# GpSimd's order in an SSD step: the low part of the next x weights, then a round's diagonal parts

**Trace summary.** One profiled execution on the slowest core, in us unless ns is written; L12 is line 12 of the kernel. 1 busy time (PEld: TensorE's weight loads), 2 busy tenths in 40 slices (PEclk: granted clock), 3 DMA queues, 4 the chain that ended last, 5 costly groups with the idle time before them and its releaser, 6 DMA issues. The chain is left out here.

```text
span 406.8 us, 6646 instructions; the slowest of 8 cores (403.8 to 406.8 us)
## 1 busy us (share of the span) xinstructions
PE 349.2 (86%) x2298; PEld 271.9 (67%) x2298; DVE 265.6 (65%) x618; ACT 237.0 (58%) x544; POOL 185.7 (46%) x170
## 2 busy tenths in 40 slices
PE   6957877799999289696988979899999789999994
PEld 5642322378788157485867978788797578978673
DVE  1479999958544528999786787765347884523312
ACT  2596775504202077747579768777736679982221
POOL 0049999806511135794966867674214431000000
PEclk9896999999955569899999989999989999999999
DMA  6489700006940064521683964754009860000000
GB/s 152 146 209 264 281 0 0 0 2 167 314 165 3 0 132 125 138 52 53 94 153 111 175 93 102 121 136 81 1 2 264 244 133 2 1 2 2 0 0 14
DMA packets 28022, 40.04 MB, mean 98 GB/s; under 512 B 16092, under 2 KB 18044, under 8 KB 26877
## 3 DMA queue, kind: packets, MB, share of 16 engines
q1 hardware_dynamic: 27989, 39.62, 39.4%
HBM read 37.83 MB, written 0.21 MB: 94 GB/s over the span
## 5 line engine op out<-in xcount | busy, mean ns | idle before, releaser
L1946 DVE SCALAR_TENSOR_TENSOR s_acc<-psum,s_conv,s_acc 128x255 f32<-128x255 f32 (+2 forms) x96 | 38.8, 473 | 13.9 <-ACT s_acc L1760 13.6
L417 POOL TENSOR_TENSOR m_drive<-m_dtu,m_b_all 128x1024 f32<-128x1024 f32 x15 | 36.2, 2422 | 24.5 <-DMA m_b_all<-m_bc_dram 24.5
L162 POOL TENSOR_TENSOR rstd<-rstd,root_power 128x2 f32<-128x2 f32 (+1 forms) x7 | 4.5, 638 | 87.3 <-DVE rstd L149 87.3
L547 PE MATMUL psum<-m_read,ident 128*128 128x512 f32 x64 | 33.2, 646 | 12.7 <-DVE m_read L697 12.7
L686 DVE TENSOR_TENSOR_SCAN m_state<-psum,m_drive 128x1024 f32<-128x1024 f32 x16 | 36.5, 2280 | 0.0
L1690 PE MATMUL psum<-s_ring_out,s_yg 128*128 128x256 f32 x128 | 31.3, 388 | 3.5 <-DVE s_yg L2001 3.5
L613 ACT ACTIVATE psum<-m_dt,m_a 128x255 f32<-128x255 f32 x64 | 26.6, 462 | 13.1 <-DVE m_state L686 13.1
L547 PEld LDWEIGHTS psum<-m_read,ident 128*128 128x128 f32 x64 | 11.4, 197 | 27.3 <-DVE m_read L697 18.5
L1690 PEld LDWEIGHTS psum<-s_ring_out,s_yg 128*128 128x128 f32 x128 | 23.6, 192 | 7.0 <-issue 4.3
L1608 PE MATMUL psum<-x_feat,s_ring_in 128*128 128x256 f32 x96 | 24.4, 399 | 0.0
L1897 POOL TENSOR_TENSOR s_sq_sum<-s_sq_sum,s_sq 128x512 f32<-128x512 f32 x15 | 20.8, 1387 | 7.7 <-ACT s_sq L1814 7.6
(11 more groups left out here) (390 smaller groups left out, 1082.0 us busy)
## 6 DMA issues: line engine op xcount, KB each, us to landing
s_ring_in<-in_s_w_in SPq DMA_DIRECT2D x32, 256.0 KB, 4.8
x_w_gu<-in_x_w_gu SPq DMA_DIRECT2D x1, 4224.0 KB
s_ring_out<-in_s_w_out SPq DMA_DIRECT2D x16, 256.0 KB, 5.2
x_w_dn<-in_x_w_dn SPq DMA_DIRECT2D x1, 2112.0 KB
f_d_w<-in_f_d_w SPq DMA_DIRECT2D x2, 1024.0 KB, 11.3
m_b_all<-m_bc_dram SPq DMA_DIRECT2D x4, 512.0 KB, 7.6
s_w_bc<-in_s_w_bc SPq DMA_DIRECT2D x1, 2048.0 KB, 11.6
a_w_q<-in_a_w_q SPq DMA_DIRECT2D x1, 2048.0 KB, 18.1
```

Of the source, the lines that this page charges most:

```text
L417: return eng.tensor_tensor(drive[:, n % SLOTS, :, :], dtu[:, :, :], b_all[:, n, :].unsqueeze(1).broadcast_to([P, MC, TOK]), ALU.mult)
L547: mm = pe.matmul(psum[:, Y + h, :], sh.ident[:, :], read[:, n % 2, part, :].rearrange("p m n -> p (m n)"), start=False, stop=n == MS - 1, ...
L1946: ins = v.scalar_tensor_tensor(out=dst[:, f, back:SEQ], in0=bank(b)[:, f, 0:SEQ - back], scalar=k.conv[:, row, SK - 1 - back:SK - back], i ...
```

**Timings so far.**

| | us |
|---|---|
| time, median of 3 runs | 408.85 (407.67 to 410.58) |
| the profiled execution: its time | 408.53 |
| the profiled execution: span of the slowest core | 406.8 |
| spans of all cores | 403.8 to 406.8 |
| TensorE (PE) busy | 349.2 (86%) |
| VectorE (DVE) busy | 265.6 (65%) |
| ScalarE (ACT) busy | 237.0 (58%) |
| GpSimd (POOL) busy | 185.7 (46%) |

**Reference program.**

```python
proj = input_states @ in_proj_w.T            # x, gate (z), B, C and dt
h_BC = silu(conv(h_BC) + conv_b)             # a causal convolution of 4 taps
dt2 = softplus(dt + dt_bias)
A_cum = cumsum(A * dt2)                      # inside a chunk of 32 tokens
Gm = einsum('bcihn,bcjhn->bcijh', C_c, B_c)  # scores inside a chunk
M = Gm * exp(_segsum(A_c))
Yd = einsum('bcijh,bcjhp->bcihp', M, hid_c)
...                                          # Yoff: the same tokens, with their decay to the chunk's end
y = (Yd + Yoff + D_res).reshape(b, s, INTER)
yg = y * silu(gate)
normed = norm_w * (yg * rsqrt(mean(yg * yg) + EPS))
return normed @ out_proj_w.T
```

**Change tried.** In GpSimd's list for a step, the low part of the next step's x weights now stands ahead of `combine`. Nothing is added or taken away.

```diff
@@ -1897,10 +1897,10 @@
             def step(i, exists):
+                if is_split(i + 1):
+                    make_w_lo(pool, i + 1, 0)
                 for r in at(i, STEPS):
                     combine(r)
-                if is_split(i + 1):
-                    make_w_lo(pool, i + 1, 0)
                 if exists(2) and i - 2 < NPAIR - 1:
                     add_squares(i - 2)
                 for r in at(i, 2 * STEPS - 1):
```

**Forecast.** TensorE, busiest in the SSD pipeline, waits mostly for x's low part (5.2 us); most returns at z. Gains of 0 (steps 7, 11), 1.4 (step 9) and 0.2 us (step 13) sum to 1.6 us: 407.3 us, range 405.0 to 409.8.

**Outcome.** New time over old: 1.0062, so slower.

The changed kernel is slower by 0.62%: the ratio of its time to that of the kernel before is 1.0062, with a 95% interval of 1.0041 to 1.0083. With 408.62 us before (the median of its 22 runs) that is 411.2 us, 2.5 us more. In some executions, 12 of the 22 of the changed kernel and its profiled one among them, cores of one or both dies run at a lower clock and take longer, so the ratios, the rows and all other times here are of executions, or of single cores, without that. The ten such times of the changed kernel are 410.27 to 413.91 us. The rows of its profile are of core 0, whose span is 408.0 us against 406.8 us before; the spans of its six usable cores are 406.0 to 408.4 us against 403.8 to 406.8 us.

A forecast was written before the change was run, and what follows sets the result against it.

The forecast's parts named there:

- Step 7 gains nothing: SSD pipeline, step 7: TensorE's 1.18 us wait for x goes, but z begins at 222.65 in either order; gain 0.
- Step 11 like step 7, no gain: SSD pipeline, step 11: taken to go the same way as step 7, so gain 0.
- Step 9 gains 1.4 us: Step 9: z's low part ends at 239.36; TensorE began z at about 240.76, x products at half clock; gain 1.4 us.
- Step 13 gains 0.2 us: SSD pipeline, step 13: removing the wait for the low part of x gives about 0.2 us.
- The combined parts come later at no cost: GpSimd's combined parts come up to 4 us later, but TensorE reads them over 10 us after that; no cost.
- The other side: Gathered gap before z (about 1.6 us, steps 7, 9, 11) drops clock to 0.50; three falls, 412 us; over 1% slower: 0.05.

**Why the prediction was wrong.**

The forecast was 407.3 us, 1.6 us less than before, by this sum: steps 7 and 11 gain nothing, step 9 gains 1.4 us, step 13 gains 0.2 us. Measured was 411.2 us (a ratio of 1.0062), outside its range and on the other side of before. The main cause: in the new order GpSimd waits 3.73 us for the high part of x before it combines at all, and that pushes GpSimd's `combine` onto VectorE's low part of z for steps 7 and 11. That part took 1.56 us instead of 0.69 us, TensorE's idle time ahead of z grew to 2.03 us, and behind it the granted clock fell to 0.50 in step 7. With `combine` alone held back until z's low part was done, the SSD pipeline took 81.7 us from the block products of step 4 to those of step 15, against 85.1 us in the changed kernel and 83.9 us before, and the whole 406.2 to 406.8 us.

- **Step 7 gains nothing: the step that failed.** The prediction put it that z "begins at 222.65 in either order", since its chain through ScalarE and VectorE doesn't shorten. It doesn't shorten, but it got longer, because the prediction moved GpSimd's operations in time and never asked what they would come to lie beside. The stretch that holds step 7's projections took 11.13 us instead of 8.60 us: 0.9 us for z's late low part and 1.6 us for the clock. With eight products of ones in that gap, matmuls that only keep TensorE busy, the clock stayed up and it took 9.47 us; with the contention taken away, 8.60 us, which is the "no gain" that was forecast.
- **Why the low part of z is slow beside GpSimd.** With GpSimd idle it takes 0.69 us, beside the last operation of `combine` (L1891) 1.56 us; GpSimd's next operation in turn takes 1.75 us where it takes 1.28 us alone. Held back until the low part is made, L1891 leaves it at 0.69 us. VectorE's product with a PSUM operand (L2001) took 0.68 us beside that next operation of GpSimd, and 0.68 us before the change with GpSimd idle. The Trainium skill (SBUF — State Buffer, "SBUF: two separate sides") says that VectorE and GpSimd share a pair of ports as an exclusive lock, which a VectorE operation with two SBUF inputs and a GpSimd operation that reads SBUF take in turn. The trace agrees: L1891, which began first, ended at 222.64 by its row, and the low part at 223.18, only 0.54 us later, while the product with a PSUM operand lost nothing. That 0.54 us is less than 0.69 us, so the low part didn't stand still for quite all of that time. The price could be read from the trace before, where the low part of z for step 13 ran beside GpSimd and took 1.82 us:

```profile
268.40 1.27 POOL L1527 TENSOR_TENSOR s_w_x<-s_ring_in,s_w_x 128x512 fp32r<-128x512 f32 x1
269.63 1.28 POOL L1897 TENSOR_TENSOR s_sq_sum<-s_sq_sum,s_sq 128x512 f32<-128x512 f32 x1
269.63 1.82 DVE L1527 TENSOR_TENSOR s_w_z<-s_ring_in,s_w_z 128x512 fp32r<-128x512 f32 x1 [1.70 <-ACT s_w_z L1791]
```

- **Step 11 like step 7, no gain: wrong by the same term.** It lost 0.86 us (9.48 us against 8.62 us): the low part of z took 1.56 us there too, and no fall followed.
- **Step 9 gains 1.4 us, as no idle time slows its x products: right in kind.** It won 2.31 us, of which the next step gave 0.67 us back, 1.64 us in all. The forecast had no term for the next step, and 1.64 us lies near 1.4 us in part by that. Of the 2.31 us, 1.58 us were the fall of the clock that no longer came: with the low part ahead in steps 6 and 10 alone, TensorE still waited 2.06 us in step 9, but at full clock, and the stretch took 8.82 us instead of 10.40 us.
- **Step 13 gains 0.2 us: too small.** It won 0.55 us (7.07 to 6.52 us). Here the collision was there before and the new order eased it: the low part of z went from 1.82 us to 1.36 us.
- **The combined parts come later at no cost: right.** No wait of TensorE for `s_mat` is among its waits between 200 and 290 us, and with the low part ahead in steps 8 and 12 alone, where `combine` is late as well, the pipeline took 81.7 us.
- **The other side was named, with its price.** The prediction's strongest way to a slower kernel was a fall of the clock behind the gathered gap, 1.7 us a time. It costs 1.6 us, but came once on each core and not three times, and the gap was 2.03 us, not 1.6 us: it takes the contention to make it that long. With contention removed the gathered gap is 1.16 us and no clock falls behind it. That the 412 us of this other side lie near the measured 411.2 us is luck, as two of its three falls never came and the contention had no term in it.

The sum as measured on core 0: +2.53 us (step 7), -2.31 and +0.67 us (step 9 and the one behind), +0.86 us (step 11), -0.55 us (step 13), together +1.2 us with what is left over. That is half of the 2.5 us. The rest is seen in the traces, though not tested. From the products of step 15 to the end of the span it is 113.7 to 113.8 us on five cores of the kernel before and 115.3 us on three, where the clock fell once more near 295 us; in the changed kernel it is 115.4 to 115.5 us on all six cores. The windows of TensorE show it, first core 2 before, then core 0 changed:

```profile
290.00:300.00 10.00, 9.61 (x78) 1.00 0.01 2
```

```profile
290.00:300.00 10.00, 9.32 (x56) 0.83 0.01 2
```

A fall of 1.6 us on five of eight cores more would make about 1 us in their mean; with the 1.3 us of the block that is 2.3 us. The mean span of a core was 407.5 us in the ten whole executions of the changed kernel, and 405.1 us and 405.4 us in 12 and 13 of the kernel before from two later sessions, so 2.0 to 2.3 us less. Why the late fall came on all cores was not found out; it did so too with `combine` held clear of z's low part, where the time was lower than before all the same.

**What to carry to other kernels.**

When an operation of GpSimd is moved ahead, look at what the operations behind it now run beside: a VectorE operation with two SBUF inputs went from 0.69 us to 1.56 us. Here the trace before had one such collision, 1.82 us, to take the price from. Where an order helps in some steps and harms in others, take them apart: ahead in steps 8 and 12 alone it was worth 2.2 us in this block, in 6 and 10 alone it cost 2.5 us. And a wait taken from a busy TensorE came back at its next semaphore, as that chain had not got shorter: 5.2 us of waits for x became 5.2 us of waits for z. A gap that grows to 2 us can cost the clock on top.

**What the runs showed of the hardware.**

Two things were not expected. The clock's fall (2.4 to 1.2 GHz, for 3.4 us, worth 1.6 us in this pipeline) moves from gap to gap. It came behind an idle time of 2.08 us in step 9 before, of 2.03 us in step 7 in the changed kernel, and of 2.03 us in step 11 when that in step 7 was filled with eight products; from step 7 on it never came where the waits ahead of x and z were 1.2 us or less. But the length of a gap alone doesn't decide. It stayed away behind 2.06 us in step 9 when one had come in step 7, and behind 2.02 us in step 11 on five of eight cores when sixteen products filled step 7, though it came on the three others. Earlier in the same pipeline all eight cores of the kernel before stood idle for 3.2 us, on core 0 until 188.72 us, and the clock of none fell behind it; with `combine` held clear it did on two of eight, at 187.5 us. The row and the window of core 0 before:

```profile
188.72 1.53 PE L1690 MATMUL psum<-s_ring_out,s_yg 128*128 128x256 f32 x6 [3.21 <-DVE s_yg L2001]
```

```profile
185.00:195.00 10.00, 6.56 (x42) 1.00 0.13 35
```

At most one fall came on a core between 205 and 285 us, however many gaps of 2 us there were. So such a fall can't be priced gap by gap; what decides where it comes stays open. And products of ones are no cheap filler: sixteen of 128x128 kept TensorE for 3.5 us at full clock, 0.22 us each, and overran the gap that they were to fill, while eight, 2.0 us, fitted it.
